# Expert stage of a decoder: rows gathered and added by indirect DMA instead of products with one-hot picks

**Trace summary.** One profiled execution on the slowest core, in us unless ns is written; L12 is line 12 of the kernel. 1 busy time (PEld: TensorE's weight loads), 2 busy tenths in 40 slices (PEclk: granted clock), 3 DMA queues, 4 the chain that ended last, 5 costly groups with the idle time before them and its releaser, 6 DMA issues. The chain is left out here.

```text
span 3361.2 us, 60387 instructions
## 1 busy us (share of the span) xinstructions
PE 2777.2 (83%) x21176; PEld 1989.0 (59%) x21176; DVE 1814.7 (54%) x5841; ACT 1326.3 (39%) x3034; POOL 300.0 (9%) x328
## 2 busy tenths in 40 slices
PE   7999898697689998994777878982799879889975
PEld 5776565596567775652555655652577756555532
DVE  3555455302345565557886775555322256569864
ACT  5776444121256664541112534541222223345433
POOL 0000210000000002000001002113001020112010
PEclk9999999555789999996888988995899989899975
DMA  2000200122200000001001000000001000000000
GB/s 98 1 0 1 72 18 1 76 92 108 90 20 1 0 0 29 1 0 39 0 0 43 1 1 10 0 0 34 1 27 38 16 14 0 4 10 10 7 1 25
DMA packets 26108, 75.00 MB, mean 22 GB/s; under 512 B 11083, under 2 KB 12371, under 8 KB 21207
## 3 DMA queue, kind: packets, MB, share of 16 engines
q1 hardware_dynamic: 25942, 72.89, 6.0%
HBM read 70.78 MB, written 2.10 MB: 22 GB/s over the span
## 5 line engine op out<-in xcount | busy, mean ns | idle before, releaser
L2555 DVE SCALAR_TENSOR_TENSOR x_res<-l2f_ps_y,l2f_by_e,x_res 128x256 f32<-128x256 f32 x128 | 55.9, 478 | 235.5 <-PE l2f_ps_y L2411 235.5
L1298 DVE CUSTOM_DVE_ANT_0 l1a_s_sb<-l1a_ps_s,causal 128x128 f32<-128x128 f32 (+1 forms) x256 | 76.0, 352 | 107.0 <-PE l1a_ps_s L1150 106.8
L820 DVE CUSTOM_DVE_ANT_0 l0x_masked<-l0x_pair,l0x_table 128x256 f32<-128x256 f32 x256 | 90.8, 420 | 62.2 <-PE l0x_pair L540 61.6
L820 DVE CUSTOM_DVE_ANT_0 l1x_masked<-l1x_pair,l1x_table 128x256 f32<-128x256 f32 x256 | 90.7, 420 | 57.7 <-PE l1x_pair L540 57.4
L1288 DVE TENSOR_TENSOR l0a_s_sb<-l0a_s_sb,causal 128x512 f32<-128x512 f32 x64 | 44.7, 699 | 128.1 <-ACT l0a_s_sb L1229 128.1
L1243 ACT ACTIVATE l1a_p_sb<-l1a_s_sb,l1a_row_min 128x128 f32<-128x128 f32 (+1 forms) x256 | 112.5, 444 | 0.2
L2925 ACT ACTIVATE l3x_e<-l3x_pair 128x1024 f32<-128x1024 f32 x64 | 62.2, 1022 | 109.3 <-PE l3x_pair L2826 109.3
L2411 PE MATMUL l2f_ps_y<-l2f_out_part,l2f_put 128*128 128x256 bf16 x768 | 90.0, 280 | 7.4 <-POOLq L2337 4.9
L824 DVE TENSOR_REDUCE l2x_peak<-l2x_pair 128x4 f32<-128x1024 f32 x64 | 75.4, 1220 | 37.4 <-PE l2x_pair L540 36.1
L2376 PE MATMUL l2f_ps_x<-l2f_pick,l2f_x_part 128*128 128x256 bf16 x768 | 87.5, 277 | 8.0 <-DVEq L2548 8.0
L820 DVE CUSTOM_DVE_ANT_0 l3a_masked<-l3a_pair,l3a_table 128x128 f32<-128x128 f32 (+1 forms) x256 | 73.7, 353 | 31.0 <-PE l3a_pair L540 30.6
(11 more groups left out here) (746 smaller groups left out, 7031.9 us busy)
## 6 DMA issues: line engine op xcount, KB each, us to landing
l0f_w<-in_l0f_w_first SPq DMA_DIRECT2D x16, 1024.0 KB, 6.6
l0f_w<-in_l0f_w_second SPq DMA_DIRECT2D x8, 1024.0 KB, 5.8
l2f_wd<-in_l2f_wd SPq DMA_DIRECT2D x8, 768.0 KB
arena<-in_l0f_w_slot SPq DMA_DIRECT2D x2, 2048.0 KB, 7.8
arena<-in_l2f_wu SPq DMA_DIRECT2D x4, 682.0 KB
arena<-in_l2a_rpb SPq DMA_DIRECT2D x1, 2144.0 KB
l2a_rpb_t<-in_l2a_rpb_t SPq DMA_DIRECT2D x1, 2144.0 KB, 9.1
ctx_t<-in_ctx_t SPq DMA_DIRECT2D x1, 2048.0 KB, 17.0
```

What stands on the lines that cost most here:

```text
L820: last = dve.tensor_tensor_reduce(masked[:, 2 * half + j, cols], src[:, j, cols], tab, 1.0, -3e38, ALU.add, ALU.max, peak[t % 2][:, i, at: ...
L1298: last = dve.tensor_tensor_reduce(s_sb[t % 2][:, j, cols], ps_s[j][:, cols], core.causal[:, i, 0:KEYS[i]], 1.0, 3e38, ALU.add, ALU.min, ro ...
```

**Old kernel.**

- median of three runs: 3361.15 us
- the profiled execution: 3362.91 us, span 3361.2 us, mean granted TensorE clock 0.885
- TensorE products busy: 2777.2 us (83%)
- TensorE weight loads busy: 1989.0 us (59%)
- VectorE busy: 1814.7 us (54%)
- ScalarE busy: 1326.3 us (39%)
- GpSimd busy: 300.0 us (9%)
- granted clock, 2300 to 2360 us: 0.50
- granted clock, 2420 to 2540 us: 1.00
- TensorE busy, 2460 to 2500 us: 37.68 of 40.00 us

**Task.**

```python
    def _L2_ffn_ref(x, Wr, br, W_up, b_up, W_down, b_down):
        ...
        B, S, H = (4, 512, 256)
        E = 8
        GS = 2
        NG = E // GS
        F = int(H * 4 * (2.0 / 3.0))
        ...
        k = n_tok // E
        xf = x.reshape(n_tok, h)
        logits = xf @ Wr + br
        Sm = jax.nn.softmax(logits, axis=-1)
        G_t, idx_t = jax.lax.top_k(Sm.T, k)
        G = G_t.T
        idx = idx_t.T
        tokens = xf[idx]
        group = jnp.arange(E) // GS
        Wu = W_up[group]
        bu = b_up[group]
        mid = jax.nn.silu(jnp.einsum('keh,ehf->kef', tokens, Wu) + bu)
        out = jnp.einsum('kef,efh->keh', mid, W_down) + b_down
        y = jnp.zeros_like(xf).at[idx].add(G[..., None] * out)
        return y.reshape(b, s, h)
    ...
    x = _layernorm(x + _L2_ffn_ref(x, ...), axis=-1)
```

**Patch.** The rows of `core.x` are stored twice to DRAM at the start of the stage: `x_rows`, to be gathered from, and `sum_rows`, to be added to. From `pick` and a small table `told` (for each token its tile, its place in the tile and its gate in three bf16 parts) TensorE makes, in 2 x 16 products of five columns, the index and the gate of each slot. GpSimd issues two indirect transfers of 128 rows to gather an expert's rows, TensorE transposes them (four transposes), ScalarE multiplies the output by the gate as it copies it, and GpSimd issues two indirect transfers that add 128 rows each to `sum_rows`. At the end of the stage `core.x` is loaded from `sum_rows` in four parts, with the statistics of the layer norm behind each. The experts' weights are held in two sets of buffers, and the loops over experts are written out instead of being loops of the engines.

```diff
-        wd = [sb(f"wd{j}", [P, len(CH), DM]) for j in range(PER)]
+        wd = [[sb(f"wd{i}{j}", [P, len(CH), DM]) for j in range(PER)] for i in range(2)]
+        wu, bu = [wu, sb("wu1", [P, FC, F])[:, :, :]], [bu, sb("bu1", [P, len(CH)])[:, :]]
+        bd = [bd, sb("bd1", [1, PER, DM])[:, :, :]]
+        x_rows, sum_rows = (nc.dram_tensor(f"l2f_{n}", (NTOK, DM), F32, kind="Internal").ap() for n in ("x_rows", "sum_rows"))
...
-        put = [sb(f"put{j}", [P, NT, ST, P], BF16) for j in range(2)]
-        x_part, out_part = sb("x_part", [P, 3, NT, DM], BF16), sb("out_part", [P, 3, ST, DM], BF16)
-        rest, ident_b = sb("rest", [P, 2, DM]), sb("ident_b", [P, P], BF16)
-        xg, ht, out = sb("xg", [P, FC, CAP]), sb("ht", [P, len(CH), CAP]), sb("out", [P, ST, DM])
+        told, told_rest = sb("told", [P, E, NT, 5], BF16), sb("told_rest", [P, E, NT])
+        found = sb("found", [P, ST, 5])
+        index, gate = sb("index", [P, E, ST], U32), sb("gate", [P, E, ST])
+        rows = [[sb(f"rows{j}{s}", [P, DM]) for s in range(ST)] for j in range(2)]
+        out = [[sb(f"out{j}{s}", [P, DM]) for s in range(ST)] for j in range(2)]
+        xg, ht = [sb(f"xg{j}", [P, FC, CAP]) for j in range(2)], sb("ht", [P, len(CH), CAP])
...
-        ps_turn = [t[:, 0, :, :].bitcast(BF16).rearrange("p i (s n) -> p i s n", s=ST) for t in ps_t]
-        ps_x = ps("ps_x", [P, FC, CAP])
+        ps_x, ps_f = ps_t[0].rearrange("p f i n -> p f (i n)"), ps("ps_f", [P, ST, 5])
...
-        def experts(eng, work):
-            with eng.Fori(0, GROUPS - 1) as g:
-                for j in range(PER):
-                    work(g * PER + j, j, False)
-            for j in range(PER):
-                work(E - PER + j, j, j == PER - 1)
+        def group_ready(eng, e):
+            g, par = e // PER, e // PER % 2
+            eng.wait_ge(group_loaded[par], 16 * (PER + (3 + PER) * (g // 2) + 3 * par))
...
-            for j in range(PER):
-                sp.dma_start(wd[j][:, :, :], st.weight("wd")[0, j]).then_inc(wu_loaded, 16)
+            rows_of = lambda d: d.rearrange("(t p) d -> p t d", p=P)
+            sp.dma_start(rows_of(x_rows), core.x[:, :, :]).then_inc(stored, 16)
+            sp.dma_start(rows_of(sum_rows), core.x[:, :, :]).then_inc(stored, 16)
+            def bring(g):
+                par = g % 2
+                if g > 0:
+                    for tile, n in ((wu, "wu"), (bu, "bu"), (bd, "bd")):
+                        sp.dma_start(tile[par], st.weight(n)[g]).then_inc(group_loaded[par], 16)
+                for j in range(PER):
+                    sp.dma_start(wd[par][j][:, :, :], st.weight("wd")[g, j]).then_inc(group_loaded[par], 16)
+            bring(0)
+            bring(1)
             if after:
                 prefetch(core, sp, after, len(core.stages))
             clear_previous(core, sp)
-            sp.wait_ge(w_loaded, w_n)
-            sp.sem_inc(wu_loaded, 16 * 3)
-            with sp.Fori(1, GROUPS) as g:
-                sp.wait_ge(down_done, g * PER + 1)
-                for tile, n in ((wu, "wu"), (bu, "bu"), (bd, "bd")):
-                    sp.dma_start(tile, st.weight(n)[g]).then_inc(wu_loaded, 16)
-                for j in range(PER):
-                    sp.dma_start(wd[j][:, :, :], st.weight("wd")[g, j]).then_inc(wu_loaded, 16)
+            for g in range(2, GROUPS):
+                sp.wait_ge(down_done, (g - 1) * PER)
+                bring(g)
+            sp.wait_ge(scattered, 16 * ST * E)
+            for i in range(4):
+                at = slice(i * NT // 4, (i + 1) * NT // 4)
+                sp.dma_start(core.x[:, at, :], rows_of(sum_rows)[:, at, :]).then_inc(summed[i], 16)
...
-            def parts(whole, first, second, third):
-                pool.tensor_tensor(second, whole, first, ALU.subtract)
-                pool.tensor_tensor(rest[:, :, :], whole, first, ALU.subtract)
-                pool.drain()
-                pool.tensor_tensor(third, rest[:, :, :], second, ALU.subtract)
-            for k in range(PAIRS):
-                at = slice(2 * k, 2 * k + 2)
-                pool.wait_ge(x_first, k + 1)
-                parts(core.x[:, at, :], *(x_part[:, i, at, :] for i in range(3)))
-                pool.drain()
-            pool.sem_inc(x_parted, 1)
-            def work(e, j, last):
+            pool.iota(told[:, :, :, 0], [[0, E], [1, NT]], base=0, channel_multiplier=0, allow_small_or_imprecise_dtypes=True)
+            pool.iota(told[:, :, :, 1], [[0, E], [0, NT]], base=0, channel_multiplier=1, allow_small_or_imprecise_dtypes=True)
+            pool.wait_ge(gates_ready, 1)
+            pool.tensor_copy(told[:, :, :, 2], by_e[:, 0:E, :])
+            pool.drain()
+            pool.tensor_tensor(told_rest[:, :, :], by_e[:, 0:E, :], told[:, :, :, 2], ALU.subtract)
+            pool.drain()
+            pool.tensor_copy(told[:, :, :, 3], told_rest[:, :, :])
+            pool.drain()
+            pool.tensor_tensor(told[:, :, :, 4], told_rest[:, :, :], told[:, :, :, 3], ALU.subtract)
+            pool.drain().then_inc(told_ready, 1)
+            def gather(e):
+                pool.wait_ge(index_ready, e + 1)
+                if e >= 2:
+                    pool.wait_ge(xg_done, e - 1)
+                for s in range(ST):
+                    pool.indirect_dma_start(out=rows[e % 2][s][:, :], out_offset=None, in_=x_rows,
+                                            in_offset=bass.IndirectOffsetOnAxis(ap=index[:, e, s:s + 1], axis=0))\
+                        .then_inc(gathered[e % 2], 16)
+            def scatter(e):
                 pool.wait_ge(down_taken, e + 1)
-                parts(out[:, :, :], *(out_part[:, i] for i in range(3)))
-                pool.drain().then_inc(out_parted, 1)
-            experts(pool, work)
+                if e >= 1:
+                    pool.wait_ge(scattered, 16 * ST * e)
+                for s in range(ST):
+                    pool.indirect_dma_start(out=sum_rows, out_offset=bass.IndirectOffsetOnAxis(ap=index[:, e, s:s + 1], axis=0),
+                                            in_=out[e % 2][s][:, :], in_offset=None, compute_op=ALU.add,
+                                            oob_is_err=True).then_inc(scattered, 16)
+            pool.wait_ge(stored, 32)
+            gather(0)
+            for e in range(E):
+                if e + 1 < E:
+                    gather(e + 1)
+                scatter(e)
             rstd_on_pool(core, pool, mv, rstd, stats_ready, rstd_ready, 1)
...
-            def gather(e, j):
+            def find(e):
                 pe.wait_ge(pick_done, e + 1)
+                if e >= 1:
+                    pe.wait_ge(index_ready, e)
+                for s in range(ST):
+                    for t in range(NT):
+                        mm = pe.matmul(ps_f[:, s, :], pick[e % 2][:, t, s * P:(s + 1) * P], told[:, e, t, :], start=t == 0, stop=t == NT - 1)
+                mm.then_inc(found_done, 1)
+            def turn(e):
+                pe.wait_ge(gathered[e % 2], 16 * ST * (e // 2 + 1))
+                if e >= 1:
+                    pe.wait_ge(xg_taken, e)
                 for f in range(FC):
-                    for t in range(NT):
-                        for i in range(3):
-                            mm = pe.matmul(ps_x[:, f, :], x_part[:, i, t, f * P:(f + 1) * P], pick[j][:, t, :],
-                                           start=t == 0 and i == 0, stop=t == NT - 1 and i == 2)
+                    for s in range(ST):
+                        mm = pe.transpose(ps_x[:, f, s * P:(s + 1) * P], rows[e % 2][s][:, f * P:(f + 1) * P], core.ident[:, :])
                 mm.then_inc(xg_done, 1)
-                for k in range(PAIRS):
-                    pe.wait_ge(turn_taken, e * PAIRS + k + 1)
-                    for i in range(2):
-                        for s in range(ST):
-                            mm = pe.transpose(ps_turn[k % 2][:, i, s, :], pick[j][:, 2 * k + i, s * P:(s + 1) * P], ident_b[:, :])
-                    mm.then_inc(turn_done, 1)
-                pe.drain().then_inc(pick_free, 1)
-            def work(e, j, last):
+            pe.wait_ge(told_ready, 1)
+            find(0)
+            find(1)
+            turn(0)
+            for e in range(E):
+                par, j = e // PER % 2, e % PER
                 pe.wait_ge(xg_taken, e + 1)
-                pe.wait_ge(wu_loaded, (e - j) * (16 * (3 + PER) // PER) + 16 * (3 + PER))
+                group_ready(pe, e)
                 for c, (at, m) in enumerate(CH):
-                    pe.wait_ge(up_taken, e * len(CH) + c + 1)
+                    if e * len(CH) + c >= 2:
+                        pe.wait_ge(up_taken, e * len(CH) + c - 1)
                     for f in range(FC):
-                        mm = pe.matmul(ps_h[c % 2][0:m, 0, :], wu[:, f, at:at + m], xg[:, f, :], start=f == 0, stop=f == FC - 1)
+                        mm = pe.matmul(ps_h[c % 2][0:m, 0, :], wu[par][:, f, at:at + m], xg[e % 2][:, f, :], start=f == 0, stop=f == FC - 1)
```

(131 more changed lines are left out.)

**Outcome.** The edit saved 5.0% of the run time.

After the change the kernel takes 3192.99 us, the median of four runs (3189.18 to 3195.46), against 3360.47 us before (four runs): a ratio of 0.9499, with a 95% interval from 0.9476 to 0.9521.

A forecast was written before the change was run, and what follows sets the result against it. The stage was taken as bound by TensorE: seven periods save 7 x (38.9 - 19) = 139 us, the start perhaps 2, the end nothing. 3361 - 140 = 3221, plus a few us: 3225 us, range 3195 to 3275.

The forecast's parts named there:

- What bound the kernel: Expert stage: TensorE bounds it, hardly pausing in the 38.9 us of one expert; only 13.2 us of projections stay.
- What was added on TensorE: Each expert: 32 five-column products at 100 ns per bf16 weight load, about 3.2 us, and four transposes beside ScalarE's gated copies.
- The handoff: Between experts: next up projection waits for transposes, gated copies and the copy of gathered rows, an estimated 2.5 us.
- The clock: Whole kernel: a few us added for a lower TensorE clock with thinner work and for slower transfers.
- The transfers: Expert loop: four indirect transfers per expert on GpSimd, price unknown, hidden up to some 4 us of issue each.
- The feared 12 us for each transfer: Expert loop: 128-row transfer keeps GpSimd 12 us, a 48 us expert, kernel about 3435 us; chance of slower 0.04.
- The start: Stage start: cold gathering traded for small products, an index, a gather and a transpose, perhaps 2 us less.
- The end: Stage end: last copy, scatters, landing, reload and last statistics take about 20 us against 21 before: no change.

**Why the prediction was right in its direction and wrong in its size.**

The forecast was 3225 us, within 3195 to 3275; measured were 3192.99 us, against 3360.47 us before.

**What bound the kernel: right, and the main cause.** The prediction read the expert loop as bound by TensorE: of 38.9 us for an expert, 25.6 us went to gathering rows by products, to transposing the picks and to spreading the output by products. The change takes these away, and an expert takes 15.2 us at the full clock. With 192 idle products for each expert put back into the changed kernel, and nothing else, it took 3344.8 us, 151.8 of the 167.5 us gained; an expert then took 34.9 us with TensorE busy without a gap. So the gain is TensorE's time. The second set of weight buffers and the written-out loops were in place in that kernel and kept little of the gain; before, every wait of TensorE that the trace shows in the loop was for a copy of ScalarE, 13.9 us in all, none for weights.

**What was added on TensorE: wrong, the step that failed.** The prediction priced the 32 five-column products at 100 ns each, 3.2 us for an expert, from the mean duration of a bf16 weight load. They take 0.82 us. A mean duration is how long one load is under way, and here the loads overlapped: those of the small products last 98 ns each on average, and 32 of them with their products take 0.82 us. The kernel before already showed it: eight pick transposes, each with such a load, stand in its timeline as

```profile
2452.74 0.54 PEld L2383 LDWEIGHTS l2f_ps_t<-l2f_ident_b,l2f_pick 128*128 128x128 bf16 x8
```

which is 67 ns each, while its row products, of 256 columns each, followed each other at 10.65 / 96 = 111 ns. With the small products done five times over, 160 of them took 4.19 us, 26 ns each. The Trainium skill, in "TensorE: Matmul & The Clock Gate", section "Wait — 56ns, not 53.3ns?", puts the least distance between products' starts at about 25 ns however few the columns: the trace agrees, with 26 ns. By that rule the small products would have been an estimated 0.8 us in the forecast. The overpriced 2.4 us are 16.8 us over the seven periods that the forecast counted, the largest single part of the miss.

**The handoff: too dear by 0.8 us.** Estimated at 2.5 us from the last down product to the next up projection, it measured 1.7 us (2408.70 to 2410.40): 0.66 us of transposes and a wait of 1.04 us. The small products also fill the 0.56 us in which TensorE waited for ScalarE ahead of each down projection. Together 1.3 us an expert, 9 us over seven. With these two corrections seven periods save 7 x (38.9 - 15.2) = 166 us instead of the forecast 139. The measured loop saved 162.2 us: 6.6 us went to the lower clock described next, and the seven periods before had taken 275.1 us, 2.8 more than 7 x 38.9.

**The clock: right in sign.** "A few us" were added for a lower clock and slower transfers. Four of the seven periods took about 16.8 us at a granted clock of 0.90, 6.6 us in all. Why the clock fell there was not tested, so the reason given, thinner work, is not shown.

**The transfers: right.** They had no price in the trace before and were expected to stay hidden. A gather of 128 rows keeps GpSimd 1.0 us and lands 2.9 us after issue, a scatter with addition 1.6 and 3.8 us. With every gather issued twice the kernel took 3196.0 us, 3.0 us more, and the period stayed 15.2 us. The feared 12 us for each transfer is far off.

**The start: a term that was missing.** Nothing was forecast for the search for the thresholds; the path up to the first pick became 9.7 us shorter. Before, GpSimd split the rows into three parts until the third round of the search, and VectorE's instructions with two inputs in SBUF stood behind it: 0.93 us for one that takes 0.17 us alone. These lines of the kernel before show it:

```profile
2302.93 0.17 DVE L2499 TENSOR_SCALAR l2f_bits<-l2f_bits 128x24 int32<-128x24 int32 x1
2303.21 0.93 DVE L2501 CUSTOM_DVE_ANT_0 l2f_gain<-l2f_gain,l2f_step 128x16 uint16<-128x16 uint16 x1
2304.07 1.15 POOL L2323 TENSOR_TENSOR l2f_rest<-x_res,l2f_x_part 128x512 f32<-128x512 f32 x1
```

Of the 9.7 us, 8.7 lie in the first three rounds and 1.0 in the operations just before them. With the split put back into the changed kernel, rounds of 7.5 us returned where the changed kernel has 3.4 us, 8.9 us in the same stretch. The Trainium skill says the same in "GPSIMD Engine Reference", section "1. Specifications": GpSimd's SBUF interfaces are shared with VectorE, in contention with VectorE instructions that have two SBUF inputs. The trace agrees: with the split put back, the instruction with one tensor input between two delayed ones kept its 0.16 us. The path from the first pick to the end of the first expert's down projection shrank by 2.6 us, where 2 were forecast.

**The end: nearly right.** No change was forecast; it became 1.9 us shorter in all. The last scatters, their landing, the reload and the statistics took 16.6 us, where spreading, adding and the statistics had taken 21.2, and 2.7 us were lost in the norm behind them.

The stage saved 176.5 us where the terms of the forecast add up to 141, of which it took off 5 for rounding, the clock and the transfers. Of the 35.5 us between them, 23.2 lie in the loop, 10.3 at the start and 1.9 at the end. And of the 176.5 us, 167.5 arrived. In one profile the 9 us lie in stages with unchanged code, whose length moves by more than that from run to run; whether the change has a part in them stays open.

**What to carry to other kernels.**

Price a short instruction of a pipelined engine by the distance between starts in the timeline (a row's time over its count), not by the mean duration of one. Where products with one-hot matrices fill the engine that bounds a stage, moving rows by indirect DMA can be nearly free, if the index is known a step ahead and the issuing engine has slack. Look also at what the removed helper work was doing to its neighbours: GpSimd's split cost some 9 us in VectorE's search for the thresholds, which seemed unrelated.

**What the runs showed of the hardware.**

- The granted clock differed from kernel to kernel. With 192 products of 256 columns more for each expert the granted clock was 1.00 throughout the loop; in the changed kernel it was 0.90 in four of seven periods; with the small products five times over it fell to 0.68 in one, though TensorE was busy 25.16 of 26.20 us there. Right behind 160 five-column products, 12 products of a down projection took 4.72 us instead of 3.03.
- Which experts pay changes from kernel to kernel: the last four in the changed kernel, the first four of those periods with the split put back (16.9 us each, then 15.3, 15.0 and 15.1).
- Behind the indirect transfers GpSimd stood idle between two ordinary operations of the norm, for nothing that the profile shows: 2.78 us, where the two are 0.14 us apart in the kernel before. With every gather issued twice, so 48 indirect transfers instead of 32, it was 4.08 us; in the other three variants it was 2.78 us again. That is 0.087 and 0.085 us for each transfer. These lines show it, the first two of the kernel after, then one of the kernel with doubled gathers and one of the kernel before:

```profile
2524.20 0.22 POOL L157 TENSOR_TENSOR l2f_rstd<-l2f_mv,eps 128x16 f32<-128x16 f32 x1 [13.23 <-DVE l2f_mv L136]
2527.20 2.94 POOL L159 TENSOR_TENSOR l2f_rstd<-l2f_rstd,half_pow 128x16 f32<-128x16 f32 x1 [2.78 <-issue]
...
2529.05 2.94 POOL L159 TENSOR_TENSOR l2f_rstd<-l2f_rstd,half_pow 128x16 f32<-128x16 f32 x1 [4.08 <-issue]
...
2699.95 2.91 POOL L159 TENSOR_TENSOR l2f_rstd<-l2f_rstd,half_pow 128x16 f32<-128x16 f32 x1
```

The length goes with the number of indirect transfers; what GpSimd does in the gap stays open.
